# Attention with its first and last batch restaged and its maxima further ahead, and expert rows added in DRAM by the scatter

**Profile.** How to read it: one execution, slowest core, us unless ns; L and a number is a source line. 1 busy time by engine, 2 the same in 40 slices (tenths; PEclk the granted TensorE clock), 3 DMA queues, 4 the chain that set the end, 5 groups by cost and what they waited for, 6 DMA issues and landing times. The chain is left out here.

```text
span 2081.2 us, 38331 instructions
## 1 busy us (share of the span) xinstructions
PE 1722.0 (83%) x12188; PEld 1156.8 (56%) x12189; DVE 1265.6 (61%) x3290; ACT 894.7 (43%) x2334; POOL 372.5 (18%) x327
## 2 busy tenths in 40 slices
PE   4997997459999999999999999644309999999980
PEld 3776886323344444444343434244208999999980
DVE  4576337728888888887878798165633333333326
ACT  0343112124776767676767676422103333333330
POOL 1000111410101010101010100156551222222220
PEclk7998998756999999999999999755559999999995
DMA  3001870032312223222223130034411111111118
GB/s 107 8 0 34 249 218 3 11 69 35 78 28 68 37 58 47 58 47 58 47 58 47 43 62 2 6 86 139 130 60 52 54 53 53 53 51 53 52 36 272
DMA packets 138687, 136.50 MB, mean 66 GB/s; under 512 B 32390, under 2 KB 133138, under 8 KB 138587
## 3 DMA queue, kind: packets, MB, share of 16 engines
q1 hardware_dynamic: 117610, 105.70, 21.5%
q0 software_dynamic: 9984, 20.51, 2.9%
q10 hardware_dynamic: 10992, 9.01, 1.3%
HBM read 94.27 MB, written 40.46 MB: 65 GB/s over the span
## 5 line engine op out<-in xcount | busy, mean ns | idle before, releaser
L1198 DVE TENSOR_REDUCE half_max<-ps 128x1 f32<-128x384 f32 x1152 | 571.4, 550 | 111.8 <-PE ps L1001 101.5
L1001 PE MATMUL ps<-short_then_w 96*128 96x384 bf16 x1152 | 386.6, 338 | 31.4 <-DMA short_then_w<-qk_parts 17.6
L1153 ACT ACTIVATE short_then_w<-ps 128x384 f32<-128x384 f32 x768 | 333.3, 493 | 119.1 <-PE ps L1010 117.3
L1010 PE MATMUL ps<-short_then_w 99*128 99x384 bf16 x1152 | 376.1, 330 | 6.4 <-DMA short_then_w<-minus_max_parts 2.9
L1746 ACT ACTIVATE hiddenT<-ps,x_proj_then_x 128x128 f32<-128x128 f32 x624 | 166.9, 399 | 294.2 <-PE ps L1709 294.2
L1010 PEld LDWEIGHTS ps<-short_then_w 99*128 99x128 bf16 x1152 | 111.0, 97 | 254.0 <-ACT short_then_w L1153 92.1
L1723 PE MATMUL ps<-gate_then_w,hiddenT 128*128 x1248 | 216.5, 330 | 0.0
L1723 PEld LDWEIGHTS ps<-gate_then_w,hiddenT 128*128 128x128 f32 x1248 | 201.4, 190 | 6.2
L1153 ACT ACTIVATE gate_then_w<-ps 128x384 f32<-128x384 f32 x384 | 167.3, 493 | 68.0 <-PE ps L1010 67.0
L1776 DVE TENSOR_TENSOR slot_out<-ps,expert_b 128x192 f32<-128x192 f32 x104 | 37.2, 358 | 249.2 <-PE ps L1723 249.2
L1001 PEld LDWEIGHTS ps<-short_then_w 96*128 96x128 bf16 x1152 | 113.2, 98 | 130.1 <-DVE half_max L1198 55.1
(11 more groups left out here) (197 smaller groups left out, 2405.5 us busy)
## 6 DMA issues: line engine op xcount, KB each, us to landing
short_then_w<-qk_parts SPq DMA_DIRECT2D x288, 96.0 KB, 3.8
toeplitz<-filt_rows SPq DMA_DIRECT2D x48, 512.0 KB, 5.3
qk_parts<-gate_then_w SPq DMA_DIRECT2D x24, 576.0 KB, 3.0
slot_rows<-slot_x SPq DMA_DIRECT2D x104, 96.0 KB, 1.9
expert_rows<-tok_y SPq DMA_DIRECT2D x16, 576.0 KB, 9.5
gate_then_w<-in_w SPq DMA_DIRECT2D x8, 576.0 KB, 6.0
out_dram<-h_resid ACTq DMA_DIRECT2D x8, 576.0 KB, 7.6
slot_rows<-slot_x SPq DMA_DIRECT2D x104, 32.5 KB, 1.8
```

The costliest lines, as they stand in the source:

```text
L1001: nc.tensor.matmul(ps[:, k % SB, 0:QH], QS[0:SPLIT, g * GH + h, i * P:(i + 1) * P], KS[0:SPLIT, g * GH + h, half * QH:(half + 1) * QH], st ...
L1010: nc.tensor.matmul(ps[:, SB + c % XB, 0:QH], KS[:, g * GH + h, j * P:(j + 1) * P], QS[:, g * GH + h, half * QH:(half + 1) * QH], start=Tru ...
L1153: nc.scalar.activation(PT[M % 3][:, h, :], ps[:, SB + c % XB, 0:QH], ACT.Exp, scale=HD ** -0.5).then_inc(exp_set, 1)
L1198: nc.vector.tensor_reduce(mx[:, g, k // 2, k % 2:k % 2 + 1], ps[:, k % SB, 0:QH], AX.X, ALU.max).then_inc(mx_set, 1)
```

**Timings so far.**

| what | value |
|---|---|
| median time of three runs | 2087.32 us |
| profiled execution, its own time | 2082.97 us |
| its span | 2081.2 us |
| TensorE busy over the span | 1722.0 us (83%) |
| VectorE / ScalarE / GpSimd busy | 1265.6 / 894.7 / 372.5 us |
| reductions to maxima (VectorE, 1152) | 550 ns each |
| exponentials (ScalarE, 1152) | 493 ns each |
| TensorE busy from 680 to 800 us, in attention | 115.87 of 120 us |
| TensorE busy from 1700 to 1980 us, in the expert stage | 280.00 of 280 us |
| final stage, 2040 to 2060 us | no TensorE, DMA 349 GB/s |
| DMA of the final stage | 9.4 MB read into SBUF, 4.7 MB stored |

**Task.**

```python
h = ln(x, ln1_g, ln1_b)
qkv = (h @ qkv_w).reshape(B, S, 3, HEADS, hd).transpose(2, 0, 3, 1, 4)
q, k, v = (qkv[0], qkv[1], qkv[2])
att = softmax(einsum('bhqd,bhkd->bhqk', q, k) * hd ** (-0.5))
o = einsum('bhqk,bhkd->bhqd', att, v).transpose(0, 2, 1, 3).reshape(B, S, D)
x = x + o @ proj_w + proj_b
h2 = ln(x, ln2_g, ln2_b).reshape(B * S, D)
wts, sel = top_k(h2 @ gate_w + gate_b, 2)
wts = softmax(wts)
cw = (one_hot(sel, E) * wts[..., None]).sum(axis=1)
for e in range(E):
    he = gelu(h2 @ w1[e] + b1[e], approximate=False)
    res = res + cw[:, e:e + 1] * (he @ w2[e] + b2[e])
return x + res.reshape(B, S, D)       # the caller adds its own residual h
```

**Change tried.**

- Batch 0 has its own preparation: all tiles are normalised at once, turned into six banks, and the affine is shared by ScalarE and VectorE. Block t of queries and keys now holds those of head group t, so group 0 is stored and loaded after the first block alone. Low parts are made on VectorE in place of GpSimd, and keys are loaded on ScalarE's queue.
- Maxima run 17 steps ahead of the exponentials, not 15, and the jobs on the minus-maxima move with them. Their three parts are made one operation at a time behind single maxima of the next step, not in a row.
- The last batch's turned outputs have a bank each, ScalarE copies them, and the projections alternate between two banks.
- Each routed row carries its weight beside its token number. In routing, the residual is stored to a DRAM tensor `total`. The expert stage multiplies by the weight and scatters with `compute_op=ALU.add` into `total`; every scatter waits until the one before has landed. The last stage is gone: `total` is copied to the output by eight DMAs within DRAM on two queues.

```diff
-        self.tok_y = nc.dram_tensor("tok_y", (TOPK * NT * P + SPARE, D), F32, kind="Internal").ap()
-        self.weight = sb("expert_weight", [P, TOPK, NT])
+        self.slot_x = nc.dram_tensor("slot_x", ((E * NT + 2 * E) * P, SLOTW), F32, kind="Internal").ap()
+
+        self.total = nc.dram_tensor("total", (NT * P + P, D), F32, kind="Internal").ap()
...
-        AHEAD = 15
+        AHEAD = 17
...
-        B6 = {2: "o21", 4: "tail0", 6: "tail1", 8: "tail2", 9: "m1", 10: "tail3", 12: "tail4", 14: "tail5", 15: "tail6",
-              16: "o00", 17: "o01", 20: "o10", 21: "m2", 26: "o11", 31: "o20", 33: "m0"}
+        B6 = {2: "o21", 4: "tail0", 6: "tail1", 7: "m1", 8: "tail2", 10: "tail3", 12: "tail4", 14: "tail5", 15: "tail6",
+              16: "o00", 17: "o01", 19: "m2", 20: "o10", 26: "o11", 31: "m0", 33: "o20"}
...
+        def load_keys(queue, g):
+
+            row = 0
+            for n in (3, 2, 1):
+                for part in range(n):
+                    src = qk_dram[part, g * P + GH * HD:(g + 1) * P, :].rearrange("(h r) t -> r h t", h=GH)
+                    queue.dma_start(KS[row:row + HD, g * GH:(g + 1) * GH, :], src).then_inc(qk_in[g], 16)
+                    row += HD
...
+                for c in range(2):
+                    for w in range(2):
+                        own = qkv_w[:, c, 0:2 * D].rearrange("k (g w n) -> k g w n", g=NG, w=2)[:, :, w, :]
+                        sp.dma_start(own, a["qkv_w"][c * HALF:(c + 1) * HALF, w * D:(w + 1) * D].rearrange("k (g n) -> k g n", g=NG)).then_inc(w_in, 16)
+                sp.dma_start(qkv_w[:, :, 2 * D:3 * D], a["qkv_w"][:, 2 * D:3 * D].rearrange("(c k) n -> k c n", c=2)).then_inc(w_in, 16)
...
-                parts_out(0, (0, 1))
-                sp.wait_ge(qk_out, 32)
-                load(0)
-                parts_out(0, (2,))
-                sp.wait_ge(qk_out, 48)
+                parts_out(0, 0)
+                sp.wait_ge(qk_out[0], 16)
+                load_queries(0)
+                parts_out(0, 1)
+                parts_out(0, 2)
                 for g in range(1, NG):
+                    sp.wait_ge(qk_out[g], 16)
...
+                def turn_first(j):
+                    pe.wait_ge(xn_set, j + 1)
+                    for c in range(2):
+                        mm = nc.tensor.transpose(ps[0:HALF, j, c * P:(c + 1) * P], xn0[:, j, c * HALF:(c + 1) * HALF], core.ident[:, :])
+                    mm.then_inc(turned0, 1)
...
+                def queries_keys_first(t, half):
+                    if t == 0:
+                        pe.wait_ge(by_act0, 2 + half)
+                        pe.wait_ge(by_dve0, 1 + 2 * half)
+                    for c in range(2):
+                        mm = nc.tensor.matmul(ps[:, FIRST_BANK[t, half], 0:QH], qkv_w[:, c, t * P:(t + 1) * P],
+                                              hT[:, c, half * QH:(half + 1) * QH], start=(c == 0), stop=(c == 1))
+                    mm.then_inc(made0, 1)
...
+                for j in range(TB + 1):
+                    if j < TB:
+                        for c in range(2):
+                            mm = nc.tensor.transpose(ps[0:HALF, j, c * P:(c + 1) * P], O[:, j, c * HALF:(c + 1) * HALF], core.ident[:, :])
+                        mm.then_inc(out_turned, 1)
+                    if j > 0:
+                        k = j - 1
+                        pe.wait_ge(out_copied, k + 1)
+                        if k > 1:
+                            pe.wait_ge(out_added, k - 1)
+                        nc.tensor.matmul(ps[:, 6 + k % 2, 0:D], oT[0:HALF, k % 2, 0, :], proj_w[0:HALF, 0, :], start=True, stop=False)
+                        nc.tensor.matmul(ps[:, 6 + k % 2, 0:D], oT[:, k % 2, 1, :], proj_w[:, 1, :], start=False, stop=True).then_inc(out_made, 1)
...
+                high_part_first(0, 0)
+                high_part_first(0, 1)
+                middle_part(0, 0)
+                for t in (1, 2):
+                    high_part_first(t, 0)
+                    high_part_first(t, 1)
+                act.wait_ge(qk_out[0], 16)
+                load_keys(act, 0)
+                middle_part(0, 1)
+                middle_part(0, 2)
...
+                for j in range(TB):
+                    act.wait_ge(out_turned, j + 1)
+                    if j > 1:
+                        act.wait_ge(out_made, j - 1)
+                    nc.scalar.activation(oT[0:HALF, j % 2, :, :], ps[0:HALF, j, 0:2 * P].rearrange("p (c t) -> p c t", c=2),
+                                         ACT.Copy).then_inc(out_copied, 1)
...
+                def low_part_first(t):
+                    dve.wait_ge(m_part, t + 1)
+                    nc.vector.tensor_tensor(parts[:, t, 2, :], R[:, t, :], parts[:, t, 1, :], ALU.subtract).then_inc(l_set, 1)
...
+                def maxima_part(b, g, k):
+
+                    at, p = (b * NG + g) * 3, nm_parts[:, g, :, :]
+                    if k == 0:
+                        dve.wait_ge(b6_free, b6(b - 1 if g == 0 else b, f"m{g}") + 2)
+                        nc.vector.tensor_copy(p[:, 0, :], nm[:, 0, :]).then_inc(nm_step, 1)
+                    else:
+                        dve.wait_ge(nm_step, at + k)
+                    if k == 1:
+                        nc.vector.tensor_tensor(nm[:, 1, :], nm[:, 0, :], p[:, 0, :], ALU.subtract).then_inc(nm_step, 1)
+                    elif k == 2:
+                        nc.vector.tensor_copy(p[:, 1, :], nm[:, 1, :]).then_inc(nm_step, 1)
+                    elif k == 3:
+                        nc.vector.tensor_tensor(p[:, 2, :], nm[:, 1, :], p[:, 1, :], ALU.subtract).then_inc(nm_set, 1)
+
+                def maxima(b, t, half, parts_of=None):
                     for q in range(half * 2, half * 2 + 2):
                         maximum(b, t, q)
+                        if parts_of is not None:
+                            maxima_part(*parts_of, q)
...
+                for b in range(B):
+                    sp.wait_ge(hx_set, b + 1)
+                    sp.dma_start(core.total[b * S:(b + 1) * S, :].rearrange("(i p) c -> p i c", p=P),
+                                 core.H[:, b * TB * D:(b + 1) * TB * D].rearrange("p (i c) -> p i c", i=TB)).then_inc(total_out, 16)
...
-                    nc.vector.tensor_copy(send[:, u, :, D], ids[:, bass.ds(n, 1), :].rearrange("p a k -> p (a k)"))
+                    nc.vector.tensor_copy(send[:, u, :, D:D + 2].rearrange("p k a -> p a k"),
+                                          tags[:, :, bass.ds(n, 1), :].rearrange("p a n k -> p a (n k)"))
...
+                sp.wait_ge(y_out, 16 * NSLOT)
+                for b in range(0, B, 2):
+                    sp.dma_start(core.out[b], total[b]).then_inc(out_done[0], 16)
+                sp.wait_ge(out_done[0], 8 * B)
...
+                def add_rows(i, u):
+                    pool.wait_ge(y_set, i * 4 + (u + 1))
+                    if not (isinstance(i, int) and u == 0):
+                        pool.wait_ge(y_out, i * 64 + u * 16)
+                    pool.sem_inc(sending, 1)
+                    pool.indirect_dma_start(core.total, bass.IndirectOffsetOnAxis(ap=ys_at[:, u, 0:1], axis=0),
+                                            ys[:, u, :], None, compute_op=ALU.add).then_inc(y_out, 16)
...
+                act.wait_ge(y_out, 16 * NSLOT)
+                for b in range(1, B, 2):
+                    act.dma_start(core.out[b], total[b]).then_inc(out_done[1], 16)
+                act.wait_ge(out_done[1], 8 * B)
...
-                                dve.wait_ge(y_out[w], (s - w) * 4)
-                            bias = core.b2[:, bass.ds(e, 1), :].rearrange("p a n -> p (a n)")
-                            nc.vector.tensor_tensor(ys[:, w, :], ps[:, 5 + t, 0:D], bias, ALU.add).then_inc(sum_set, 1)
-                            nc.vector.tensor_copy(ys_at[:, w, :], xs[:, (2 * (u - 2) + t) % U, D + REST:D + REST + 1]).then_inc(y_set, 1)
+                                dve.wait_ge(y_out, s * 16 - 48)
+                            nc.vector.tensor_copy(ys_at[:, w, :], xs[:, slot, D + REST:D + REST + 1]).then_inc(part_set, 1)
+                            dve.wait_ge(sum_set, s + 1)
+                            nc.vector.tensor_scalar(ys[:, w, :], yb[:, t, :], xs[:, slot, D + REST + 1:D + REST + 2], None, ALU.mult).then_inc(part_set, 1)
+                            dve.wait_ge(part_set, s * 2 + 2)
+                            dve.sem_inc(y_set, 1)
...
-def combine_phase(core):
```

More of the change, by code:

```diff
@@ L54 @@
 NSLOT = NT * TOPK + E
-SPARE = 2 * E * P
+SLOTW = D + 2
 REST = D - P
@@ L830, in b6 @@
                 return len(FIRST) + (B - 1) * len(ORDER) + LATE.index(what)
-            return b * len(ORDER) + (1 + len(FIRST) - len(ORDER) + ORDER.index(what))
-        def prep_bank(j, banks):
-            return JB if banks == 1 else VB + j % 2
+            none = 1 if b == B - 1 and ORDER.index(what) > ORDER.index("m0") else 0
+            return b * len(ORDER) + (1 + len(FIRST) - len(ORDER) + ORDER.index(what) - none)
         def jobs_at(M, first, last):
```

(101 more changed lines are left out.)

195 lines of the change are left out of this document (82 added, 113 removed).

**Estimate beforehand.** The prediction summed savings and costs in serial chains, waits and copies over four places: -29 + 2 - 6 - 8 + 2 - 33 = -72 us, from 2087.3 to about 2016 us, with a range of 1992 to 2050 us.

**Outcome.** The kernel now needs 3.8% less time.

The changed kernel takes 2007.7 us (median of four runs, 2006.85 to 2010.56) against 2088.7 us for the kernel before (now the median of four runs): a ratio of 0.9616, 95% interval 0.9599 to 0.9633. The profiled executions have spans of 2004.6 and 2081.2 us, 76.6 us apart, and these 76.6 us can be followed from stage to stage. The profiled execution of before took 2082.97 us, less than any of its four timed ones, so the medians lie 4 us further apart.

What follows compares the result with a forecast made beforehand.

Steps and rivals of the forecast that it cites:

- The start of attention: From the stage's first DMA to the first score product: 53.5 us of serial chain become an estimated 24, so -29 us.
- the step that counted on two queues for the loads: Start of attention: keys and queries load on two queues, part of the new chain estimated at 24 us; no separate size.
- Two more steps of maxima ahead of the exponentials: Before the exponentials: eight more products at 0.46 us add 3.7 us; two lighter steps at the end leave net +2.
- The steady batches: Middle of attention, TensorE full but for some 5%: shorter pauses at the minus-maxima may give 6 us.
- The end of attention: Four turn-and-project jobs that each waited for VectorE: a bank per turned tile and ScalarE copying save about 8 us.
- Routing: Routing stage: storing 4.7 MB of residual rows ahead of weights costs perhaps 2 us.
- The end of the kernel: After the experts: one more serial scatter (+2 us) and about 18 us of copying replace the combining, -33 us.
- The copies: End of the kernel: a 4.7 MB copy within DRAM, against 14.2 MB moved before, takes about 18 us.
- The failed step: Experts: an adding scatter takes 3 to 4 us and hides; one more serial scatter at the end adds 2 us.
- The strongest rival: Experts: adding scatters of 5.5 us overtake the 4.4 us per tile, adding 114 us, so 2130 us; slower had chance 0.07.

**Why the forecast held, and which steps missed.**

The kernel became 81.0 us faster (2088.7 to 2007.7) and 72 were forecast, so the direction and the time came out. That it came so near is in part luck: the long middle of attention gave 13.9 us more than forecast, the end of the kernel 7.8 us less and the start of attention 4.0 us less. The main cause is that serial stretches in which TensorE hardly worked became shorter: 25.0 us at the attention's start, 9.8 us at its end and 25.2 us behind the experts, 60 of the 76.6 us between the traces. Another 19.9 us came out of the long middle of attention. With the new attention alone the kernel took 2031.5 us, with the new routing, scatter and copies alone 2062.9 us, each against about 2087.4; 55.8 and 24.6 us add up to the whole. How attention's share divides between its start, middle and end is read from the traces. With both changes to the middle taken back (15 steps of lead, parts in a row) the kernel still took 2022.0 us and not 2087.5: the restaged start and end and the new expert half bring the greater part by themselves.

**The start of attention, forecast -29 us: mechanism right, size off.** First score product 28.5 us after the stage's first DMA and not 53.5, so -25.0. The gain is that the first block alone is stored and loaded: the loads start 18.1 us into the stage and not 43.6. The 24 us forecast for the new chain were too few by 4.5: the first product of queries and keys still waits for the weights, 6.6 us into the stage, and the step that counted on two queues for the loads missed, as it is 10.5 us from the first load's issue to the first score product, and was 9.9 us with one queue.

**Two more steps of maxima ahead of the exponentials, forecast +3.7 us there and net +2 with lighter steps at the end: right in kind.** It took 2.7 us; some 1.8 us come back at the end (an estimate, worked out below).

**The steady batches, forecast -6 us: the term that was mis-sized most.** First to last exponential product went from 832.7 to 812.8 us. The forecast took it for short pauses at the minus-maxima alone, the three operations and small DMAs that bring the negated maxima into the products. The tests split it: going from 15 to 17 steps ahead with the parts in a row saves 5.1 us (826.5 to 821.4), and spreading the parts at 17 steps another 8.6 us (821.4 to 812.8). Some of the first is not faster work: two steps fewer run with maxima beside them, at about 2.9 us each, and two more without, at about 2.0, which makes the 1.8 us above. Spreading keeps VectorE's four short operations from holding up maxima; TensorE's waits for maxima are 10.0 us in a row and 4.2 us spread. Of the remaining 6.2 us, 2.0 lie in the first four steps, where the table of the exponential is now loaded beforehand and the granted clock stays at 1.2 GHz for less long (3.8 us and not 7.5 with 15 steps of lead, 5.6 us in the changed kernel); 4.2 us stay unexplained.

**What was not seen at all: the two parts of this change need each other.** Spread parts with 15 steps of lead took 2072.7 us, 51 us slower than in a row with 15 (2022.0). The last part then ends 3.1 us after the negation starts instead of 1.4, and TensorE waits up to 3.6 us for the small DMAs. This costs twice: TensorE is idle 28.3 us longer, and 22.7 us go to products that run longer, as the granted clock falls to 1.2 GHz again and again behind such waits (0.96 of 2.4 GHz on average over these steps, and 1.00 in a row). The lead pays 4.6 us by itself (2022.0 to 2017.4 us) and makes the spreading possible.

**The end of attention, forecast -8 us: right.** From the last exponential product to routing's first DMA 25.2 us became 15.4.

**Routing, forecast +2 us: right.** 209.0 us became 210.2, with 4.7 MB more stored in it.

**The end of the kernel, forecast -33 us: a step failed.** It gave 25.2 us. The copies went as forecast: 17.4 us for 4.7 MB against about 18. The failed step is that an adding scatter takes 3 to 4 us and hides beside TensorE, with 2 us left at the end. The landing is in that range, about 3.5 us, but the chain takes 4.3 us from one scatter to the next, with the rest until GpSimd issues the next one. That is TensorE's own pace of 4.30 us per tile, so an early delay is never caught up: the first scatter starts 1.5 us behind its bias addition, the one of the tile added at 1956.83 us 5.5 us behind. The forecast also took the tiles as evenly spaced, one per 4.4 us. They end in pairs, and the last four end within 5.8 us, while their scatters still take 4.3 us each, which adds 7.0 us: the last scatter is issued 12.9 us after the last bias addition. With scatters that wait for one another but overwrite instead of adding, the link took 3.1 us, that tail fell to 5.1 us and the time to 1998.4 us. The experts themselves did not slow down (462.4 and 462.0 us), and no wait of VectorE for a free output buffer appears: four buffers absorb the lag.

**The strongest rival, 2130 us through scatters of 5.5 us, did not occur, but it was near.** The chain sits at the stage's pace of 4.3 us per tile, so what a scatter took beyond that would fall on nearly each of 104 tiles. No run here had a slower scatter.

Each scatter has to wait for the one before, as two tiles can add to one token's row. The Trainium skill, "DMA: Bandwidth & Descriptors", section "Rules for kernel authors", says that an accumulating DMA reads its destination and writes it later and that a write landing in between is lost. No run here shows such a loss, as none issued adds without the wait.

**What to carry to other kernels.**

- Look for stretches between stages in which the widest engine stands idle, and start the next consumer from the first block of data that it can use. The savings of separate stages add up: here 55.8 us for all of attention and 24.6 us for the expert half alone, 81.0 together.
- When scatters must run one behind the other, compare the whole link, issue, landing and the wait for the next issue, with the time that the stage has per tile. Parity already costs a tail at the end, and the tail grows where the last tiles come out faster than the average: take their spacing from the trace.
- Spreading short operations between long ones takes them off the path of the long ones but makes their own result later. Test it together with the lead that its consumer has, never by itself, and look at the granted clock of the slow variant: here it made almost half of the loss.

**What the runs showed of the hardware that was not expected.**

An adding scatter of 128 rows of 768 bytes took GpSimd 1.55 us to issue and 3.6 us to land, a plain one 0.96 and 2.3 us in the same serial chain. The queue of GpSimd's DMAs from 1600 to 1900 us, first of the kernel before, then after, with packets, MB and share of 16 engines:

```profile
q0 software_dynamic: 3312, 6.79, 6.7%
```

```profile
q0 software_dynamic: 9852, 6.72, 21.2%
```

69 and 68 scatters make 48 packets each when they overwrite and 145 when they add, at nearly the same bytes, and the time of the packets trebles as well. The Trainium skill, "Collectives: The Full Stack", section "The bandwidth ceiling: the fold count and why AG ≠ RS ≠ AR", says of the reduce step of a collective that its add needs two source reads and so two source descriptors per chunk. For these scatters the trace agrees in direction; it counts packets, and its factor is 3 and not 2.

Eight copies within DRAM of 576 KB each, on two queues, moved 4.7 MB in 17.4 us. The final stage of before took 46.3 us from its first DMA to the end (2034.89 to 2081.2 us) for 14.2 MB in and out of SBUF.
